# The first batch's block-diagonal keys of layer 0: mask products on GpSimd and VectorE in place of block DMAs

## Chip, core and metric

One core of a Trainium2 chip runs the whole program in one launch. The metric is the device time of one execution in microseconds (us). TensorE (PE in the profile) does matrix products, VectorE (DVE), ScalarE (ACT) and GpSimd (POOL) elementwise work, and SyncE (SP) issues most of the DMA transfers. Each engine runs its own stream of instructions in order, and the streams meet only at semaphores.

## The reference, cut to what matters

Two cross-attention layers on a batch of 8, with 256 queries, 77 keys, an embedding of 256 and 16 heads of 16.

```python
def layer0(value, key, query, mask):          # value = key = ctx_1024 (8, 77, 256), query = x (8, 256, 256)
    v = value.reshape(B, -1, 16, 16) @ wv     # the same 16x16 matrix for every head
    k = key.reshape(B, -1, 16, 16) @ wk
    q = query.reshape(B, -1, 16, 16) @ wq
    scores = einsum("bqhd,bkhd->bhqk", q, k)  # masked where mask == 0
    attn = softmax(scores / sqrt(256))
    out = einsum("bhqk,bkhd->bqhd", attn, v).reshape(B, S, E)
    x = layernorm(out @ w_out + b_out + query, g1, beta1)
    return layernorm(relu(x @ w_ff1 + b_ff1) @ w_ff2 + b_ff2 + x, g2, beta2)

def layer1(query, key, value, mask):          # query = layer0's result, key = value = ctx_1024
    q, k, v = heads(query @ W_Q.T), heads(key @ W_K.T), heads(value @ W_V.T)
    p = softmax(where(mask == 1, -1e9, q k^T / sqrt(16)))
    return layernorm(merge(p v) @ W_O.T + query, gamma, beta)
```

## The kernel before, in words

The loop runs over the 8 batches and is software-pipelined: body `i` does the first layer of batch `b = i`, the second layer of batch `p = i - 1`, and ends the second layer of batch `t = i - 2`. Each engine's order within a body is written out by hand; where it needs another engine's result it waits for a count on a semaphore.

Scores. For a layer there are four units (`UNITS`): two tiles of 128 queries (`qt`) by two halves of the embedding (`half`, 8 heads each). A unit's scores for 8 heads lie in two PSUM banks of 4 heads by 77 keys. Per bank, `scores` (L377) first adds the mask as a bf16 product (L394) and then multiplies the queries by the keys (L398 for layer 0, L374 for layer 1). So that one product gives the scores of four heads, the keys stand in a block-diagonal tile `k_bd`: partition rows belong to heads, and row group h holds the keys of its head in column block h and zeros elsewhere. The tile has two parts per half (`r` = 0 and 1): the high part of the keys (rounded to fp32r) and the low part (what the rounding left). In layer 0 the 128 partitions hold 64 rows of four heads twice, to go with the high and low part of the queries.

Making `k_bd[0]`. TensorE makes the keys (`keys`, L432, from `ctx_t` and the folded weight `g_bd`, L440) into `ring[2]`. ScalarE copies them to `k_s[:, 0]` as fp32r (`high_part`, L1023), VectorE subtracts to get `k_s[:, 1]` (`low_part`, L752). Then SyncE issues eight transfers (`keys_to_blocks`, L288), one for each group of 16 partitions, from `k_s` into the blocks on the diagonal of `k_bd`; each counts 16 on `k_bd_moved`. The zeros off the diagonal are written once, by GpSimd's memsets (L1201), before the first transfer. TensorE waits for `k_bd_moved` ahead of a batch's first scores (L387); ScalarE waits for it before it overwrites `k_s` (L1127).

Start of the program. SyncE issues all first loads in order, then waits for the memset and issues the eight block transfers of batch 0 (L321), then goes into the loop, where it loads the next batch's `x_t`, `ctx_t`, `mask0`, `ctx_ab`. ScalarE issues the first `x_t` and `ident`. VectorE makes `g_bd`, the bias, the low part of `x_t` (L750), the low keys, and then `wv_bd` (L781, for TensorE's fold of the value weight into the output weight, L563) and the columns of ones in `v_bd` (L786), and goes on to the row maxima (L794) and differences (L801) of the scores. GpSimd does the memsets, waits for the ones, makes the block values (L1174), and later the low part of `w2` (L1224) at the time when VectorE splits the second batch's `x_t`.

Of the kernel before, what the change touches and what calls it, by code (L numbers as in the profile page):

```python
# [28 lines left out]
F32 = mybir.dt.float32  # L29
# [3 lines left out]
ALU = mybir.AluOpType  # L33
# [3 lines left out]
P = 128  # L37
B = 8
S = 256
KEYS = 77  # L40
# [3 lines left out]
HD = E // HEADS  # L44
QT = S // P
EC = E // P
FC = FF // P
HH = HEADS // EC
UNITS = QT * EC
BANKS = 2  # L50
BH = HH // BANKS
# [3 lines left out]
SIDE = BH * HD  # L55
# [12 lines left out]
def build(nc, d, out):  # L68
    ctx = ExitStack()
    with ctx:  # L70
        def sb(name, shape, dt=F32):
            return ctx.enter_context(nc.sbuf_tensor(name, shape, dt))
# [4 lines left out]
        def sem(name):  # L77
            return ctx.enter_context(nc.semaphore(name))

        def pair(name):  # L80
            return [sem(f"{name}_l0"), sem(f"{name}_l1")]
# [2 lines left out]
        ident = sb("ident", [P, P])  # L84
        ident_b = sb("ident_b", [P, P], BF16)
        head_mask = sb("head_mask", [P, HH])
        v_mask = sb("v_mask", [P, 2, 2 * PAIRS, PW])
        cols = sb("cols", [P, 4 * EC + FC])
        rows = sb("rows", [P, 8, E])
# [38 lines left out]
        k_s = [sb("k_s0", [P, 2, EC, BANKS, KEYS], F32R), sb("k_s1", [P, 2, EC, KEYS], F32R)]  # L128
        k_bd = [sb(f"k_bd{n}", [P, 2, EC, HH, KEYS], F32R) for n in range(2)]
# [32 lines left out]

        ld_const = sem("ld_const")
        ld_fold = sem("ld_fold")
        ld_v_mask = sem("ld_v_mask")
        ld_wout = sem("ld_wout")
        ld_rows = sem("ld_rows")
# [36 lines left out]
        k_a_ready = pair("k_a_ready")  # L204
        k_b_ready = pair("k_b_ready")
        x_a_ready = sem("x_a_ready")
        x_b_ready = sem("x_b_ready")
        k_bd_zeroed = pair("k_bd_zeroed")
        k_bd_moved = pair("k_bd_moved")
        ctx_a_ready = sem("ctx_a_ready")  # L210
        ctx_b_ready = sem("ctx_b_ready")
# [60 lines left out]
        def later(b):  # L272

            return not (isinstance(b, int) and b == 0)
# [3 lines left out]
        def _(sp):  # L278
# [3 lines left out]
            def load_ctx_t(layer, b):  # L282
                sp.dma_start(ctx_t[layer][:], of_batch(d["ctx_t"], b)).then_inc(ld_ctx_t[layer], 16)

            def load_mask(layer, b):
                sp.dma_start(m_i[layer][:], of_batch(d["mask0" if layer == 0 else "mask1"], b)).then_inc(ld_mask[layer], 16)

            def keys_to_blocks(layer, b):  # L288

                sp.wait_ge(k_b_ready[layer], nth(b, 1))  # L290
                for r in range(HH):
                    rows = slice(r * HD, (r + 1) * HD)
                    if layer == 0:
                        h = r % BH
                        dst = k_bd[0][rows].rearrange("p r c (n h) k -> p (r c n) h k", n=BANKS)[:, :, h, :]
                        src = k_s[0][rows].rearrange("p r c n k -> p (r c n) k")
                    else:
                        dst = k_bd[1][rows].rearrange("p r c h k -> p (r c) h k")[:, :, r, :]
                        src = k_s[1][rows].rearrange("p r c k -> p (r c) k")
                    sp.dma_start(dst.bitcast(F32), src.bitcast(F32)).then_inc(k_bd_moved[layer], 16)  # L300
# [2 lines left out]
            sp.dma_start(wq_rep[:], d["wq_rep"]).then_inc(ld_fold, 16)  # L303
            sp.dma_start(head_mask[:], d["head_mask"]).then_inc(ld_fold, 16)
            load_ctx_t(0, 0)
            load_mask(0, 0)
            sp.dma_start(v_mask[:], d["v_mask"]).then_inc(ld_v_mask, 16)
            sp.dma_start(ctx_ab[:], of_batch(d["ctx_ab"], 0)).then_inc(ld_ctx_ab, 16)
# [8 lines left out]
            sp.dma_start(wo1[:], d["wo1"]).then_inc(ld_qo1w, 16)  # L317
            sp.dma_start(wk1[:], d["wk1"]).then_inc(ld_kv1w, 16)
            sp.dma_start(wv1[:], d["wv1"]).then_inc(ld_kv1w, 16)
            sp.wait_ge(k_bd_zeroed[0], 1)  # L320
            keys_to_blocks(0, 0)  # L321
            sp.wait_ge(k_bd_zeroed[1], 1)

            def body(i, b, p, t):
                if p is not None:
# [44 lines left out]
        def _(pe):  # L370
# [6 lines left out]
            def scores(layer, b, u, before):  # L377

                qt, half = u // EC, u % EC
                if u == 0:  # L380
                    if layer == 0:
                        pe.wait_ge(x_b_ready, nth(b, 2, 1))
                    pe.wait_ge(bias_ready[layer], nth(b, 1))
                if layer == 1 and qt == 0:
                    pe.wait_ge(q_b_ready, nth(b, EC, half))
                if u == 0:
                    pe.wait_ge(k_bd_moved[layer], 16 * HH * b + 16 * HH)  # L387
                for n in range(BANKS):

                    if before is not None:  # L390
                        pe.wait_ge(diff_ready[before[0]], nth(before[1], UNITS * BANKS, before[2] * BANKS + n))
                    o = p_s[:, n, 0:BH * KEYS]
                    bias = m_bias[layer][:, qt if layer else 0, :].unsqueeze(1).to_broadcast((P, BH, KEYS))
                    pe.matmul(o, ident_b[:], bias, start=True, stop=False)  # L394
                    tile, heads = slice(qt * P, (qt + 1) * P), slice(n * BH, (n + 1) * BH)
                    if layer == 0:
                        for r in range(2):
                            last = pe.matmul(o, x_s[:, n, half, tile], k_bd[0][:, r, half, heads, :], start=False, stop=(r == 1))  # L398
                    else:
                        last = products(o, lambda l: q_s[:, l, half, tile], lambda r: k_bd[1][:, r, half, heads, :],  # L400
                                        False, True)
                    last.then_inc(scores_mm[layer], 1)
# [333 lines left out]
        def _(dve):  # L736
# [9 lines left out]
            def low_x(b, n):  # L746
# [2 lines left out]
                dst = slice((1 - n) * SIDE, (2 - n) * SIDE)  # L749
                dve.tensor_tensor(x_s[dst, n], x_t[dst, n], x_s[dst, n].bitcast(F32), ALU.subtract).then_inc(x_b_ready, 1)  # L750

            def low_part(split, src, a_ready, count, done):  # L752

                dve.wait_ge(a_ready, count)
                dve.tensor_tensor(flat(split[:, 1]), src, flat(split[:, 0]).bitcast(F32), ALU.subtract).then_inc(done, 1)
# [21 lines left out]
            for n in range(BANKS):  # L777
                low_x(0, n)
            low_part(k_s[0], ring[2][:, 0:EC * BANKS * KEYS], k_a_ready[0], 1, k_b_ready[0])
            dve.wait_ge(ld_wout, 32)  # L780
            dve.tensor_tensor(wv_bd[:].rearrange("p (h c) -> p h c", h=HH), wv_rep[:].rearrange("p (h c) -> p h c", h=HH),  # L781
                              by_head, ALU.mult).then_inc(wv_bd_ready, 1)
# [222 lines left out]
        def _(act):  # L1005
# [56 lines left out]
            def body(i, b, p, t):  # L1062
# [61 lines left out]
                if p is not None:  # L1124
                    high_query(p, ring[0])
                if more(b):
                    act.wait_ge(k_bd_moved[0], 16 * HH * b + 16 * HH)  # L1127
                    high_part(k_s[0], ring[2][:, 0:EC * BANKS * KEYS], k_mm[0], nth(b + 1, 1), k_a_ready[0])
                if not later(b):
                    act.activation(w2_s[:, 0, FC // 2:], w2[:, FC // 2:], ACT.Copy).then_inc(w2_a_ready, 1)  # L1130
# [38 lines left out]

        @block.gpsimd  # L1170
        def _(pool):
            def block_values_0(b):
                pool.wait_ge(ld_ctx_ab, 16 * b + 16)
                pool.tensor_tensor(v_bd[0][:, :, :, 0:2 * HD], ctx_ab[:].rearrange("p a (j c) -> p a j c", c=2 * HD),  # L1174
                                   v_mask[:, :, :, 0:2 * HD], ALU.mult).then_inc(v_bd_ready[0], 1)
# [21 lines left out]
            pool.memset(neg_half[:], -0.5).then_inc(half_ready, 1)  # L1197
            pool.memset(eps[:], EPS).then_inc(half_ready, 1)
            pool.wait_ge(half_ready, 2)
            for layer in range(2):  # L1200
                pool.memset(k_bd[layer][:].bitcast(F32), 0.0).then_inc(k_bd_zeroed[layer], 1)  # L1201
            pool.wait_ge(ld_v_mask, 16)
            pool.wait_ge(ones_ready, 2)
            block_values_0(0)
# [139 lines left out]
```

## Time and profile before

| | us |
|---|---|
| median of 3 runs | 408.43 |
| lowest and highest | 408.04, 408.78 |
| the profiled execution | 406.19 |
| span of the core in it | 404.1 |

Busy shares of the span, by the profile's page: TensorE 89%, VectorE 64%, ScalarE 48%, GpSimd 40%. The page cuts the span into 40 slices of 10.1 us, and its digits are tenths of a slice. In TensorE's line the first three slices have 2, 0 and 7, the fifth 7, and nearly all later ones 9; the DMA digits of the first two are 7 and 9. The page's own mean of the granted clock is 0.966 of 2.4 GHz; 0.50 means 1.2 GHz. An engine's idle time is charged to what released the next instruction; it costs time only where that engine is the one that sets the end.

### The profile page before, as it was taken

To read this page: it belongs to the slowest core of one execution; us is meant where nothing else is said; L and a number is where in the kernel's file an instruction comes from. 1 tells how busy PE (TensorE), PEld (TensorE's weight loads), DVE (VectorE), ACT (ScalarE), POOL (GpSimd) and SP (SyncE) were. 2 spreads that over 40 slices of the span, in tenths; PEclk is the share of its full clock that TensorE was granted. 3 is DMA by queue.
4 is the path that set the end of the run, shared out by engine and by line. 5 is a ranking of instruction groups with operands and counts; after the bars stand their busy time and mean duration, and the time that the engine had idled before them with its cause. 6 is when DMAs were issued, how large, how long until landed. Compare 5 with 4: busy or idle time off the path is not lost.

```text
span 404.1 us, 8199 instructions
## 1 busy us (share of the span) xinstructions
PE 359.3 (89%) x2862; PEld 343.9 (85%) x2862; DVE 260.4 (64%) x618; ACT 192.9 (48%) x411; POOL 162.5 (40%) x165
## 2 busy tenths in 40 slices
PE   2077789998999999999999999999999999978782
PEld 2066789987999999999999999999999999977771
DVE  3058454686478956885688667884689566923574
ACT  2037236444735482648354745465545834470240
POOL 4204175006700493029502870079006920393051
PEclk9999579999999999999999999999999999998898
DMA  7940204011300214020402041102311110010001
GB/s 274 370 148 2 58 14 145 2 27 36 122 35 10 52 34 149 0 57 28 155 0 57 0 136 48 30 27 70 113 17 41 38 40 2 2 34 10 0 0 54
DMA packets 25652, 24.58 MB, mean 61 GB/s; under 512 B 16896, under 2 KB 18464, under 8 KB 25248
## 3 DMA queue, kind: packets, MB, share of 16 engines
q1 hardware_dynamic: 25344, 23.73, 20.0%
q10 hardware_dynamic: 288, 0.59, 0.4%
q8 instruction: 12, 0.20, 0.2%
q14 instruction: 8, 0.07, 0.0%
HBM read 18.42 MB, written 2.10 MB: 51 GB/s over the span
## 4 chain that ended last, share of the span: by engine, by line
issue 38%; PE 24%; POOL 23%; DVE 7%; DMA 3%; ACT 2%; SPq 2%; POOLq 1%; DVEq 0%; ACTq 0%
PE ring L374 9%; POOL h_s L1180 7%; POOL x_res L1192 4%; PE p_v L425 3%; POOL rstd L1186 2%; POOL x_res L1194 2%; POOL o_n L1192 2%; PE p_s L374 2%; DMA k_bd<-k_s 2%; PE p_t L412 2%; POOL x_n L1217 2%; POOL ctx_s L1229 2%; PE p_s L394 2%; POOL v_bd L1174 1%; DVE xhat L843 1%
## 5 line engine op out<-in xcount | busy, mean ns | idle before, releaser
L794 DVE TENSOR_REDUCE neg_max<-p_s 128x4 f32<-128x308 f32 x128 | 58.5, 476 | 57.7 <-PE p_s L398 53.7
L1184 POOL TENSOR_TENSOR var_eps<-mean_var,eps 128x2 f32<-128x2 f32 x23 | 4.5, 195 | 191.0 <-DVE mean_var L828 149.1
L1021 ACT ACTIVATE prob_t<-p_t 128x640 f32<-128x640 f32 x64 | 45.3, 708 | 71.1 <-PE p_t L413 70.7
L425 PE MATMUL p_v<-v_bd,prob_t 128*128 128x34 f32 x512 | 64.0, 270 | 1.8 <-ACT prob_t L1021 1.8
L425 PEld LDWEIGHTS p_v<-v_bd,prob_t 128*128 128x128 f32 x512 | 62.5, 191 | 3.3 <-ACT prob_t L1021 2.6
L1011 ACT ACTIVATE prob<-diff 128x512 f32<-128x512 f32 x64 | 40.9, 640 | 43.3 <-DVE diff L801 42.8
L801 DVE TENSOR_TENSOR diff<-p_s,neg_max 128x308 f32<-128x308 f32 x128 | 54.7, 469 | 0.1
L374 PE MATMUL ring<-w_s,h_s 128*128 128x256 f32 x384 | 51.6, 290 | 3.3 <-POOL h_s L1180 2.9
L394 PE MATMUL p_s<-m_bias,ident_b 128*128 128x308 bf16 x128 | 39.3, 307 | 17.0 <-DMA k_bd<-k_s 14.1
L374 PEld LDWEIGHTS ring<-w_s,h_s 128*128 128x128 f32 x384 | 47.6, 194 | 5.8 <-POOL h_s L1180 5.8
L374 PE MATMUL ring<-xn_s,w_s 128*128 128x256 f32 x384 | 49.6, 285 | 0.0
L374 PEld LDWEIGHTS ring<-xn_s,w_s 128*128 128x128 f32 x384 | 46.9, 190 | 0.1
L1180 POOL TENSOR_TENSOR h_s<-w,h_s 128x512 fp32r<-128x512 f32 x32 | 40.3, 1281 | 8.8 <-ACT w L1054 8.8
L374 PE MATMUL p_s<-k_bd,q_s 128*128 128x308 f32 x192 | 40.6, 339 | 0.0
L412 PE MATMUL p_t<-ident,prob 128*128 128x128 f32 x256 | 38.5, 273 | 0.0
L394 PEld LDWEIGHTS p_s<-m_bias,ident_b 128*128 128x128 bf16 x128 | 12.4, 97 | 24.9 <-issue 17.5
L1053 ACT ACTIVATE h_s<-ring,shift_cols 128x256 fp32r<-128x256 f32 x64 | 31.3, 489 | 4.5 <-PE ring L374 4.5
L398 PE MATMUL p_s<-k_bd,x_s 128*128 128x308 f32 x128 | 32.1, 363 | 0.0
L1054 ACT ACTIVATE w<-ring,shift_cols 128x256 f32<-128x256 f32 x64 | 31.7, 495 | 0.0
L412 PEld LDWEIGHTS p_t<-ident,prob 128*128 128x128 f32 x256 | 30.9, 141 | 0.4 <-ACT prob L1013 0.2
L428 PE MATMUL p_v<-v_bd,prob_t 128*128 128x136 f32 x128 | 30.6, 321 | 0.0
L1027 ACT ACTIVATE att_s<-ring 128x512 fp32r<-128x512 f32 x15 | 9.0, 598 | 45.1 <-PE ring L460 45.1
(101 smaller groups left out, 643.1 us busy)
## 6 DMA issues: line engine op xcount, KB each, us to landing
ctx_t<-in_ctx_t SPq DMA_DIRECT2D x16, 256.0 KB, 3.9
x_t<-in_x_t SPq DMA_DIRECT2D x7, 512.0 KB, 3.6
k_bd<-k_s SPq DMA_DIRECT2D x64, 38.5 KB, 2.2
ctx_ab<-in_ctx_ab SPq DMA_DIRECT2D x8, 256.0 KB, 4.0
w<-in_w SPq DMA_DIRECT2D x2, 1024.0 KB, 7.7
x_n<-in_x_n SPq DMA_DIRECT2D x8, 256.0 KB, 2.9
out<-o_n SPq DMA_DIRECT2D x7, 256.0 KB, 2.0
k_bd<-k_s SPq DMA_DIRECT2D x64, 19.2 KB, 1.9
```

What stands on the lines that cost most here:

```text
L374: last = pe.matmul(o, lhs(l), rhs(r), start=start and n == 0, stop=stop and n == 2)
L394: pe.matmul(o, ident_b[:], bias, start=True, stop=False)
L398: last = pe.matmul(o, x_s[:, n, half, tile], k_bd[0][:, r, half, heads, :], start=False, stop=(r == 1))
L412: pe.transpose(p_t[:, 0, j * P:(j + 1) * P], prob[:, j * P:(j + 1) * P], ident[:])
L425: pe.matmul(pv_all[:, half * PAIRS + j, :], prob_t[:, j * P:(j + 1) * P], v_bd[layer][:, 0, half * PAIRS + j, :], start=(half == 0 and j = ...
L794: dve.tensor_reduce(neg_max[:, n * BH:(n + 1) * BH], four[:, n], AX_X, ALU.max, negate=True)\
L801: dve.tensor_tensor(diff[:, n * BH:(n + 1) * BH], four[:, n], neg_max[:, n * BH:(n + 1) * BH].unsqueeze(2).to_broadcast((P, BH, KEYS)), AL ...
L1011: act.activation(prob[:, 0:HH * K_A].rearrange("p (h k) -> p h k", h=HH), diff[:, :, 0:K_A], ACT.Exp, scale=SCALE[layer])
L1021: act.activation(prob_t[:], pt_flat, ACT.Copy).then_inc(prob_t_ready[layer], 1)
L1053: act.activation(h_s[:, 0, f, :], z, ACT.Relu, bias=h_shift[:, f:f + 1])
L1054: act.activation(h_t[:, f, :], z, ACT.Relu, bias=h_shift[:, f:f + 1]).then_inc(h_ready, 1)
L1180: pool.tensor_tensor(h_s[:, 1, f], h_t[:, f], h_s[:, 0, f].bitcast(F32), ALU.subtract).then_inc(h_split, 1)
```

## The change

The first batch's `k_bd[0]` is no longer written by a memset and eight transfers. A new constant `side_mask` (128 partitions by 4 heads of a bank, 1 where the partition's row belongs to the head) is loaded by SyncE ahead of `mask0`. GpSimd multiplies the high keys of each half by it (two instructions, `first_high_keys`), VectorE the low keys (two, `first_low_keys`); each instruction writes all 616 columns of its part, zeros too. TensorE waits, for the units of the first query tile, for the counts of these products, half by half. From the second batch on the transfers write the same blocks as before, and their counts are lower by one batch.

```diff
--- before.py
+++ after.py
@@ -84,6 +84,7 @@
         ident = sb("ident", [P, P])
         ident_b = sb("ident_b", [P, P], BF16)
         head_mask = sb("head_mask", [P, HH])
+        side_mask = sb("side_mask", [P, BH])
         v_mask = sb("v_mask", [P, 2, 2 * PAIRS, PW])
         cols = sb("cols", [P, 4 * EC + FC])
         rows = sb("rows", [P, 8, E])
@@ -162,6 +163,7 @@
 
         ld_const = sem("ld_const")
         ld_fold = sem("ld_fold")
+        ld_side_mask = sem("ld_side_mask")
         ld_v_mask = sem("ld_v_mask")
         ld_wout = sem("ld_wout")
         ld_rows = sem("ld_rows")
@@ -205,7 +207,9 @@
         k_b_ready = pair("k_b_ready")
         x_a_ready = sem("x_a_ready")
         x_b_ready = sem("x_b_ready")
-        k_bd_zeroed = pair("k_bd_zeroed")
+        k_bd_zeroed = sem("k_bd_zeroed")
+        k_bd_first_hi = sem("k_bd_first_hi")
+        k_bd_first_lo = sem("k_bd_first_lo")
         k_bd_moved = pair("k_bd_moved")
         ctx_a_ready = sem("ctx_a_ready")
         ctx_b_ready = sem("ctx_b_ready")
@@ -303,6 +307,7 @@
             sp.dma_start(wq_rep[:], d["wq_rep"]).then_inc(ld_fold, 16)
             sp.dma_start(head_mask[:], d["head_mask"]).then_inc(ld_fold, 16)
             load_ctx_t(0, 0)
+            sp.dma_start(side_mask[:], d["side_mask"]).then_inc(ld_side_mask, 16)
             load_mask(0, 0)
             sp.dma_start(v_mask[:], d["v_mask"]).then_inc(ld_v_mask, 16)
             sp.dma_start(ctx_ab[:], of_batch(d["ctx_ab"], 0)).then_inc(ld_ctx_ab, 16)
@@ -317,9 +322,7 @@
             sp.dma_start(wo1[:], d["wo1"]).then_inc(ld_qo1w, 16)
             sp.dma_start(wk1[:], d["wk1"]).then_inc(ld_kv1w, 16)
             sp.dma_start(wv1[:], d["wv1"]).then_inc(ld_kv1w, 16)
-            sp.wait_ge(k_bd_zeroed[0], 1)
-            keys_to_blocks(0, 0)
-            sp.wait_ge(k_bd_zeroed[1], 1)
+            sp.wait_ge(k_bd_zeroed, 1)
 
             def body(i, b, p, t):
                 if p is not None:
@@ -383,8 +386,13 @@
                     pe.wait_ge(bias_ready[layer], nth(b, 1))
                 if layer == 1 and qt == 0:
                     pe.wait_ge(q_b_ready, nth(b, EC, half))
-                if u == 0:
-                    pe.wait_ge(k_bd_moved[layer], 16 * HH * b + 16 * HH)
+                if layer == 0 and not later(b):
+                    if qt == 0:
+                        pe.wait_ge(k_bd_first_hi, half + 1)
+                        pe.wait_ge(k_bd_first_lo, half + 1)
+                elif u == 0:
+
+                    pe.wait_ge(k_bd_moved[layer], 16 * HH * b + 16 * HH * layer)
                 for n in range(BANKS):
 
                     if before is not None:
@@ -749,6 +757,13 @@
                 dst = slice((1 - n) * SIDE, (2 - n) * SIDE)
                 dve.tensor_tensor(x_s[dst, n], x_t[dst, n], x_s[dst, n].bitcast(F32), ALU.subtract).then_inc(x_b_ready, 1)
 
+            def first_low_keys(c):
+
+                wide = (P, BANKS, BH, KEYS)
+                dve.tensor_tensor(k_bd[0][:, 1, c].rearrange("p (n h) k -> p n h k", n=BANKS),
+                                  k_s[0][:, 1, c].bitcast(F32).unsqueeze(2).to_broadcast(wide),
+                                  side_mask[:].unsqueeze(1).unsqueeze(3).to_broadcast(wide), ALU.mult).then_inc(k_bd_first_lo, 1)
+
             def low_part(split, src, a_ready, count, done):
 
                 dve.wait_ge(a_ready, count)
@@ -777,6 +792,10 @@
             for n in range(BANKS):
                 low_x(0, n)
             low_part(k_s[0], ring[2][:, 0:EC * BANKS * KEYS], k_a_ready[0], 1, k_b_ready[0])
+            dve.wait_ge(ld_side_mask, 16)
+            dve.wait_ge(k_b_ready[0], 1)
+            for c in range(EC):
+                first_low_keys(c)
             dve.wait_ge(ld_wout, 32)
             dve.tensor_tensor(wv_bd[:].rearrange("p (h c) -> p h c", h=HH), wv_rep[:].rearrange("p (h c) -> p h c", h=HH),
                               by_head, ALU.mult).then_inc(wv_bd_ready, 1)
@@ -1124,7 +1143,11 @@
                 if p is not None:
                     high_query(p, ring[0])
                 if more(b):
-                    act.wait_ge(k_bd_moved[0], 16 * HH * b + 16 * HH)
+                    if later(b):
+                        act.wait_ge(k_bd_moved[0], 16 * HH * b)
+                    else:
+                        act.wait_ge(k_bd_first_hi, EC)
+                        act.wait_ge(k_bd_first_lo, EC)
                     high_part(k_s[0], ring[2][:, 0:EC * BANKS * KEYS], k_mm[0], nth(b + 1, 1), k_a_ready[0])
                 if not later(b):
                     act.activation(w2_s[:, 0, FC // 2:], w2[:, FC // 2:], ACT.Copy).then_inc(w2_a_ready, 1)
@@ -1169,6 +1192,13 @@
 
         @block.gpsimd
         def _(pool):
+            def first_high_keys(c):
+
+                wide = (P, BANKS, BH, KEYS)
+                pool.tensor_tensor(k_bd[0][:, 0, c].rearrange("p (n h) k -> p n h k", n=BANKS),
+                                   k_s[0][:, 0, c].bitcast(F32).unsqueeze(2).to_broadcast(wide),
+                                   side_mask[:].unsqueeze(1).unsqueeze(3).to_broadcast(wide), ALU.mult).then_inc(k_bd_first_hi, 1)
+
             def block_values_0(b):
                 pool.wait_ge(ld_ctx_ab, 16 * b + 16)
                 pool.tensor_tensor(v_bd[0][:, :, :, 0:2 * HD], ctx_ab[:].rearrange("p a (j c) -> p a j c", c=2 * HD),
@@ -1197,8 +1227,11 @@
             pool.memset(neg_half[:], -0.5).then_inc(half_ready, 1)
             pool.memset(eps[:], EPS).then_inc(half_ready, 1)
             pool.wait_ge(half_ready, 2)
-            for layer in range(2):
-                pool.memset(k_bd[layer][:].bitcast(F32), 0.0).then_inc(k_bd_zeroed[layer], 1)
+            pool.memset(k_bd[1][:].bitcast(F32), 0.0).then_inc(k_bd_zeroed, 1)
+            pool.wait_ge(ld_side_mask, 16)
+            pool.wait_ge(k_a_ready[0], 1)
+            for c in range(EC):
+                first_high_keys(c)
             pool.wait_ge(ld_v_mask, 16)
             pool.wait_ge(ones_ready, 2)
             block_values_0(0)
@@ -1319,6 +1352,7 @@
         "mask1": by_batch(a["mask_BxSxS2_ik1"]),
         "ident": np.eye(P, dtype=np.float32),
         "head_mask": head_mask,
+        "side_mask": (row[:, None] % SIDE // HD == np.arange(BH)[None, :]).astype(np.float32),
         "v_mask": v_mask,
         "rows": np.broadcast_to(np.stack(row_vectors)[None], (P, 8, E)),
         "cols": np.concatenate(col_vectors, axis=1),
```

## Rows read from the trace of the kernel before

**Rows 1.** The page's head: the span and its instructions.

```profile
span 404.1 us, 8199 instructions
```

**Rows 2.** Waits, first 60 us: engine, line, releaser; total us, times, longest us.

```profile
PE p_s L394 <- DMA k_bd<-k_s: 14.1, 1, 14.1
```

**Rows 3.** Chain of waits, first 30 us: start us, us, what.

```profile
1.64 3.35 DMA head_mask<-in_head_mask
...
8.50 0.44 ACT k_s L1027
...
9.56 0.74 SPq L300
...
15.35 7.09 DMA k_bd<-k_s
...
22.57 0.42 PE p_s L394
```

**Rows 4.** Timeline, first 52 us: start, us, engine, line, operation; idle before, releaser.

```profile
8.96 0.48 DVE L755 TENSOR_TENSOR k_s<-ring,k_s 128x308 fp32r<-128x308 f32 x1 [0.86 <-ACT k_s L1027]
...
9.36 0.28 DVE L781 TENSOR_TENSOR wv_bd<-wv_rep,head_mask 128x128 f32<-128x128 f32 x1
9.55 0.26 DVE L786 COPY v_bd<-v_mask 128x32 f32<-128x32 f32 x2
...
9.96 1.18 POOL L1174 TENSOR_TENSOR v_bd<-ctx_ab,v_mask 128x512 f32<-128x512 f32 x1 [4.79 <-DVE v_bd L786]
...
23.61 0.48 DVE L794 TENSOR_REDUCE neg_max<-p_s 128x4 f32<-128x308 f32 x1 [13.79 <-PE p_s L398]
...
24.09 1.65 PE L563 MATMUL ring<-w_out,wv_bd 128*128 128x256 f32 x4
...
27.17 0.50 PE L522 MATMUL ring<-cols,w 128*128 128x1 f32 x4
```

**Rows 5.** Lines by form, GpSimd and VectorE: count, busy us, mean ns, idle before.

```profile
L1192 POOL TENSOR_TENSOR x_res<-xhat,rows 128x512 f32<-128x512 f32 x16 | 21.0, 1311 | 0.8 <-DVE xhat L843 0.8
...
L1224 POOL TENSOR_TENSOR w_s<-w,w_s 128x1024 fp32r<-128x1024 f32 x2 | 4.7, 2352 | 20.2 <-ACT w_s L1117 19.8 <-ACT w_s L1130 0.4
...
L755 DVE TENSOR_TENSOR xn_s<-ring,xn_s 128x512 fp32r<-128x512 f32 x16 | 10.9, 679 | 3.2 <-ACT xn_s L1027 2.3
...
L755 DVE TENSOR_TENSOR k_s<-ring,k_s 128x308 fp32r<-128x308 f32 x8 | 3.8, 470 | 0.9 <-ACT k_s L1027 0.9
...
L781 DVE TENSOR_TENSOR wv_bd<-wv_rep,head_mask 128x128 f32<-128x128 f32 x1 | 0.3, 282 | 0.0
```

**Rows 6.** Timeline, 34 to 42 us, and 76 to 84 us for the last.

```profile
35.44 2.37 POOL L1224 TENSOR_TENSOR w_s<-w,w_s 128x1024 fp32r<-128x1024 f32 x1 [19.81 <-ACT w_s L1117]
...
36.34 4.78 DVE L750 TENSOR_TENSOR x_s<-x_t,x_s 64x512 fp32r<-64x512 f32 x2 [0.75 <-ACT x_s L1033]
...
38.24 2.34 POOL L1224 TENSOR_TENSOR w_s<-w,w_s 128x1024 fp32r<-128x1024 f32 x1 [0.43 <-ACT w_s L1130]
...
78.92 1.41 DVE L750 TENSOR_TENSOR x_s<-x_t,x_s 64x512 fp32r<-64x512 f32 x2 [0.96 <-ACT x_s L1033]
```

**Rows 7.** DMA issues of the first 60 us: KB each, median us to landing.

```profile
rows<-in_rows SPq DMA_DIRECT2D x1, 1024.0 KB, 7.6
...
x_t<-in_x_t SPq DMA_DIRECT2D x1, 512.0 KB, 7.1
...
wv<-in_wv SPq DMA_DIRECT2D x1, 256.0 KB, 11.2
```

**Rows 8.** Windows: length; busy us of PE, PEld, DVE, ACT, POOL; clock; DMA share; GB/s.

```profile
39.00:56.07 17.07, 11.84 (x54) 11.69 (x55) 10.16 (x18) 3.32 (x7) 7.62 (x8) 0.50 0.16 34
41.86:49.80 7.94, 7.84 (x36) 7.72 (x36) 2.79 (x9) 2.43 (x5) 0.41 (x2) 0.50 0.33 69
```

**Rows 9.** Windows of line 374 alone: length; PE, PEld busy; clock; DMA; GB/s.

```profile
41.86:49.80 7.94, 2.90 (x12) 2.63 (x12) 0.50 0.33 69
66.00:71.00 5.00, 2.73 (x23) 2.55 (x23) 1.00 0.24 68
```

## The prediction

> **What bounds the kernel now.** I read the page first: a span of 404.1 us in an execution of 406.19 us, TensorE busy for most of it except in the first slices of the busy digits [rows 1]. The steady loop repeats unchanged by the edit, so I went to the start. The list of waits of the first 60 us has one large wait of TensorE: its first score instruction, the bias product of line 394, waits 14.1 us for the transfers that write `k_bd` [rows 2]. The chain of waits of the first 30 us shows why [rows 3]: ScalarE writes the high part of the keys at 8.50 (0.44 us), VectorE the low part, SyncE issues eight transfers from 9.56 on, the last has been issued by 15.35 and lands after 7.09 us, and TensorE starts at 22.57. The timeline of the same stretch shows that nothing else of the path is late: VectorE's low keys start at 8.96, GpSimd has been idle since 5.2 (4.79 us before 9.96), the memsets of `k_bd` behind it, and VectorE's next work of the path, the first maximum, waits 13.79 us and starts at 23.61 [rows 4]. All later work hangs on these scores by semaphores, none on the time of day, unless a load lands late. So the gain is the distance by which the first scores and the first maximum come forward, less what is late next.
>
> **What goes.** The eight block transfers of batch 0 and their wait. SyncE gets through its queue some 6 us sooner (9.56 to 15.95), so the loads for the second batch are issued from about 10.0 instead of about 16.0. One of the two equal memsets on GpSimd goes too; it lies before 5.2, and GpSimd has nothing to do from there until 9.0, so I count it at nothing.
>
> **What is added on SyncE.** One small load, `side_mask`, put ahead of `mask0`. Every issue behind it is about 0.45 us later. The nearest row is `head_mask`, also a small one: 3.35 us from its issue to its landing [rows 3]. Issued near 2.6, `side_mask` lands near 6.0, and with the slowest preload's 11.2 us it would land at 13.8 [rows 7]; I take 6.0, as it is ahead of the large loads. The later `mask0` can hold up VectorE's bias, but VectorE idles 0.86 us before the low keys [rows 4], which hides a delay of 0.45. So nothing is added.
>
> **What is added on GpSimd.** Two products over 616 elements per partition (2 banks x 4 heads x 77 keys), `first_high_keys`. Rows of the same engine and kind, two inputs in SBUF: 1024 elements 2.352 us, 512 elements 1.19 to 1.311 us [rows 4, 5]. That is 2.3 to 2.5 ns an element with next to no fixed part, so 616 elements take 1.42 to 1.57; I take 1.5, as the broadcast form (1.311) is the nearest. They start when the high keys are there, 8.94 plus about 0.07: the first runs 9.0 to 10.5, the second would run to 12.0. The lower bound is 1.42 each. For the upper bound I take twice the row, 3.0 each, as the mask is read with one value for 77 elements, and no GpSimd row has that. The Trainium skill, GPSIMD Engine Reference, section 3.1 "Elementwise", gives about 2.6 cycles for an element of such a product; by it, at the 1.2 GHz that its overview names, a product would take about 1.33 us, an estimate, and the pair would be done some 0.3 us sooner than by my rows.
>
> **What is added on VectorE.** Two products of 616 elements, `first_low_keys`. Its rows: 512 elements 0.679, 308 elements 0.470, so 1.02 ns an element and 0.155 fixed; the head mask product, whose mask is broadcast in just this way, has 128 elements and 0.282, on the same line [rows 5]. So 0.79 each alone. But they have both inputs in SBUF, and GpSimd is at work then. What that does is seen once in the trace: at 36.34 VectorE splits `x_t`, two instructions that take 1.41 us later and 4.78 us here, while GpSimd subtracts in `w2_s` from 35.44 for 2.37 and from 38.24 for 2.34 [rows 6]. VectorE waits until GpSimd has ended. GpSimd itself is not slower (2.37 and 2.34, as the mean of the form). The low keys' own subtraction reads PSUM and one SBUF tile; I take it as free of this and done at 9.44. So the first low product stands from 9.5 on, behind the first high product.
>
> There are two orders from there, and I can't tell them apart by rows. (a) VectorE gets in between the two GpSimd products: low one at 10.5 to 11.1, the second high one is pushed to about 12.4, low two to 13.05. TensorE starts at about 11.2, `wv_bd` and the two copies of ones follow (0.28 and 0.26, rows 4, with 0.1 of overlap each as there) and VectorE is free at 13.45 for the first maximum. That is 10.15 before 23.61. (b) GpSimd runs both products through: low one ends at 12.05 + 0.65 = 12.7, TensorE starts at 12.8, the first maximum follows TensorE by 1.04 as now (22.57 to 23.61) at 13.8; VectorE has done low two, `wv_bd` and the copies by 13.75. That is 9.8. In (a) the maximum of the second bank needs no wait of its own, which gives 0.25 more, 10.4. I take 10.1, between them. The row that speaks for (a) is the first `x_s` instruction: GpSimd ended at 37.81, began again at 38.24, and VectorE got through about there [rows 6]; but that gap was one of a wait. The Trainium skill, SBUF — State Buffer, section "Who interferes with whom", makes the shared port an exclusive lock for the whole instruction and says that issue order decides who blocks; by that rule low one, standing since 9.5, goes ahead of the second high product, and the result is (a); the stretched `x_s` rows agree with the lock.
>
> **What is queued behind.** On VectorE, behind the two low products: `wv_bd`, for which TensorE's four fold products wait. They started at 24.09 [rows 4] and now could at 13.4 to 14.5; `wv_bd` is there by 13.7, in time. Behind it the copies of ones, for which GpSimd's `block_values_0` waits: it ran at 9.96 for 1.18 [rows 4], and comes to about 14 to 15.2. TensorE's first value product asks for it only after the first column of line 522, which ran at 27.17 [rows 4] and comes to 17.1. Nothing is late there. For ScalarE the new wait in the loop's first body (on the two counts of products) is over long before it is reached.
>
> **What could be late next: the loads.** All preloads are issued ahead of the first block transfer, by 9.56, and the slowest took 11.2 us, so they are all there by 20.8; `rows`, wanted first (line 522 at 27.17 - 10.1 = 17.1), took 7.6 [rows 7] and was issued some 3.5 us before the block transfers, so it is there near 13.6. `w2` is wanted by ScalarE about 1.1 before GpSimd's 35.44 [rows 6], now near 24.2, and lands by 20.8. The second batch's `x_t` took 7.1 [rows 7] from 16.0, so 23.1, and ScalarE wants it about 1.1 before VectorE's 36.34 [rows 6], now near 25.1. Even at its old landing it is in time, and it is issued 6 us sooner with 1024 pieces of 308 bytes less in the queues. So no load takes the place of the wait.
>
> **The later collision stays.** GpSimd's `w2_s` and VectorE's `x_s` hang on ScalarE, which moves with the rest, so their meeting at 36 to 41 moves too and costs as much. With it stays TensorE's idle stretch of 3.5 us (until 41.86), after which the granted clock is 0.50, the 1.2 GHz level, from 39.00 to 56.07, with 11.84 us of TensorE's work in it [rows 8]. Line 374 shows the price: 12 matmuls in 2.90 us there, 23 in 2.73 at the 2.4 GHz level, 242 against 119 ns [rows 9]. So this stretch costs up to 5.9 us. Where the clock falls and rises against the work may shift; each us of it more or less is worth half a us. I expect about the same.
>
> **Sum.** 406.19 - 10.1 = 396.1 for an execution like the profiled one. The profiled one lies 2.24 below the median of the timed runs (408.43, 408.04 to 408.78); the shift is the same for both, so 408.43 - 10.1 = 398.3 us.
>
> **Rivals.**
> 1. The products on GpSimd take twice the row (3.0 each). High one ends at 12.0, high two at 15.1, the low ones with it, the first maximum comes at 16.25 to 16.9: a gain of 7.4 to 6.7, 401.4 us. For it: 77-fold reads of one value on GpSimd have no row. Against: on VectorE broadcasting costs nothing, and GpSimd's rows over broadcast vectors (1.311) are hardly longer than others.
> 2. The two engines don't hinder each other here. Low products 9.5 to 11.0, TensorE starts behind high one at 10.6, first maximum at 11.64: a gain of 12.0, 396.5 us. Against it are the `x_s` rows.
> 3. The start moves, and the idle stretch near 39 falls so that the clock does not drop, or much less: up to 5.9 more, 392.4 us. For it: TensorE works until 38.3, so the idle time is short. Against: nothing in the edit shortens it.
> 4. Slower: the clock. After the same idle stretch TensorE stays at 1.2 GHz for three more such stretches instead of rising at 56. That is 3 x 11.84 = 35.5 us of work at the low level, half of it lost, 408.43 - 10.1 + 17.8 = 416 us. It decides from 20.2 us of extra TensorE work at the low level on, since half of it must exceed 10.1. For it: TensorE was busy for 7.84 of the 7.94 us after 41.86 and the clock stayed at 0.50 all the same [rows 8]. Against: the work that ended it (the same products and line 374's stream) comes again in the same order.
> 5. The edit doesn't bring it: some absolute time, such as a load, holds the work from 24 to 36 in place. No change, 408.4 us. It would need `x_t` to land at 35, 12 us after its present landing.
>
> **How the numbers follow.** The forecast, with both orders, 0.68 (its own range 397.3 to 399.3); rival 1 0.11, rival 2 0.09, rival 3 0.07, rival 4 0.03, rival 5 0.02. The range reaches over rivals 1 and 2, whose unknown costs are its bounds, with 0.2 to 0.7 us for the measurement and the clock's steps: 395.8 to 401.6. Faster by over 0.2% (0.8 us, about what a measurement can tell from no change) 0.95, within it 0.02, slower 0.03.
>
> **What would show it.** Timeline: GpSimd's two products of 616 elements start near 9.0 and take 1.5 each; VectorE's first takes far over 0.79 (from 9.5 on). If the first low product ends near 11.1 it was order (a), near 12.7 order (b), near 10.3 rival 2. TensorE's first score product starts between 11.2 and 12.8, the first maximum at 13.4 to 13.8. The wait on `k_bd` transfers is gone from the first 60 us, no load stands in its place in the list of waits, `x_s` is again stretched (near 26 to 31), and the granted clock is again 0.50 for some 17 us from near 29. The prediction is wrong if a load or a count holds TensorE between 14 and 30, if the GpSimd products take over 2 us, or if the low stretch of the clock is much longer or shorter.

## The result, and the profile after

The changed kernel takes 395.11 us (median of 4 runs, 394.86 to 395.22) against 408.49 us (408.04 to 408.78) in the same comparison: ratio 0.9681, 95% interval 0.9652 to 0.9709. That is 13.4 us faster. 10.1 were forecast, and the time lies 0.7 below the range. Two later comparisons of the unchanged pair gave 0.9698 (0.9664 to 0.9732) and 0.9693 (0.9663 to 0.9723), 12.4 and 12.6 us. The profiled execution took 395.17 us with a span of 393.1, so the two profiled executions differ by 11.0 us only. Where the other two come from is the subject of the experiments.

The chain of waits of the changed kernel from its start (start, length, what) takes the place of the chain of before [rows 3]:

```profile
1.64 3.05 DMA head_mask<-in_head_mask
...
8.21 0.44 ACT k_s L1046
...
8.67 0.49 DVE k_s L770
...
9.25 2.54 DVE k_bd L763 x2
...
12.32 0.29 DVE wv_bd L800
```

No transfer stands between the keys and the scores, and VectorE carries the chain. Its timeline (start, length, engine, line, operation, idle before) has the lines that answer to [rows 4]:

```profile
8.78 2.95 POOL L1198 TENSOR_TENSOR k_bd<-k_s,side_mask 128x616 fp32r<-128x616 f32 x2 [5.71 <-ACT k_s L1046]
9.25 3.14 DVE L763 TENSOR_TENSOR k_bd<-k_s,side_mask 128x616 fp32r<-128x616 f32 x2
...
10.80 0.41 PE L402 MATMUL p_s<-m_bias,ident_b 128*128 128x308 bf16 x1 [2.63 <-DVE k_bd L763]
...
12.32 0.28 DVE L800 TENSOR_TENSOR wv_bd<-wv_rep,head_mask 128x128 f32<-128x128 f32 x1
...
12.52 0.26 DVE L805 COPY v_bd<-v_mask 128x32 f32<-128x32 f32 x2
...
12.81 0.86 DVE L813 TENSOR_REDUCE neg_max<-p_s 128x4 f32<-128x308 f32 x2
...
24.35 2.37 POOL L1257 TENSOR_TENSOR w_s<-w,w_s 128x1024 fp32r<-128x1024 f32 x1 [6.32 <-ACT w_s L1136]
...
25.25 4.78 DVE L758 TENSOR_TENSOR x_s<-x_t,x_s 64x512 fp32r<-64x512 f32 x2 [0.75 <-ACT x_s L1052]
```

The first scores start at 10.80 instead of 22.57, 11.77 sooner; the first maximum at 12.81 instead of 23.61, 10.80 sooner. The collision of [rows 6] is there again, with the same 4.78 us, 11.09 sooner, and behind it the low stretch of the clock, with TensorE's work of [rows 8] (length, busy us of PE, PEld, DVE, ACT, POOL, clock, DMA share, GB/s):

```profile
28.05:45.05 17.00, 11.90 (x55) 11.75 (x56) 10.03 (x18) 3.33 (x7) 7.55 (x8) 0.50 0.19 34
```

In the list of waits of the first 60 us (engine, line, releaser; total, times, longest), the wait of [rows 2] has shrunk to what VectorE leaves of it, and no load of the second batch holds TensorE:

```profile
PE p_s L402 <- DVE k_bd L763: 2.6, 1, 2.6
```

The two products of each engine, one by one (shortest, median, longest in ns, first and last start):

```profile
L1198 POOL TENSOR_TENSOR k_bd<-k_s,side_mask x2: 1218/1498/1777, 8.8 to 10.0; 128x616 fp32r<-128x616 f32 x2
```

```profile
L763 DVE TENSOR_TENSOR k_bd<-k_s,side_mask x2: 1405/1610/1814, 9.3 to 10.6; 128x616 fp32r<-128x616 f32 x2
```

Read together: GpSimd's first product runs alone, 8.78 to 10.0, 1.22 us. VectorE's first stands from 9.25 and ends 0.65 after it, at 10.65. GpSimd's second, started at 10.0, takes 1.78, about 0.56 more. VectorE's second stands behind it until 12.4. This is order (a) of the prediction.

### The profile page after: what moved, and what is told of

Read it like the earlier page. It is cut to its first block, busy times and chain, and to the rows that moved or that the text cites. A ratio compares the mean times of both kernels' runs of the same rounds, so it can differ in the third digit from the quotient of the medians.

```text
span 393.1 us, 8198 instructions
## 1 busy us (share of the span) xinstructions
PE 359.3 (91%) x2862; PEld 343.5 (87%) x2862; DVE 264.2 (67%) x620; ACT 193.2 (49%) x411; POOL 163.5 (42%) x166
## 4 chain that ended last, share of the span: by engine, by line
issue 39%; PE 24%; POOL 24%; DVE 7%; ACT 2%; POOLq 1%; DMA 1%; DVEq 0%; SPq 0%
PE ring L377 9%; POOL h_s L1210 7%; POOL x_res L1222 4%; PE p_v L433 4%; POOL rstd L1216 2%; POOL x_res L1224 2%; POOL o_n L1222 2%; PE p_s L377 2%; PE p_t L420 2%; POOL x_n L1250 2%; POOL ctx_s L1262 2%; POOL v_bd L1204 2%; DVE xhat L862 1%; PE p_s L402 1%; PE p_v L436 1%
## 5 line engine op out<-in xcount | busy, mean ns | idle before, releaser
L420 PE MATMUL p_t<-ident,prob 128*128 128x128 f32 x256 | 38.5, 273 | 0.0
L377 PEld LDWEIGHTS p_s<-k_bd,q_s 128*128 128x128 f32 x192 | 30.2, 191 | 0.2
## 6 DMA issues: line engine op xcount, KB each, us to landing
k_bd<-k_s SPq DMA_DIRECT2D x56, 38.5 KB, 2.2
```

Of the source, the lines that this page charges most:

```text
L377: last = pe.matmul(o, lhs(l), rhs(r), start=start and n == 0, stop=stop and n == 2)
L420: pe.transpose(p_t[:, 0, j * P:(j + 1) * P], prob[:, j * P:(j + 1) * P], ident[:])
```

## The experiments

The question was why the medians differ by 12.4 to 13.4 us where the first two profiles differ by 11.0 and the working said 10.1. Theory A: the landing of the block transfers differs between executions of the kernel before, and its first profile had an early one. Theory B: the granted clock makes the difference. A job below is a set of kernels timed on one chip with the kernel before beside them; the ratios are to that. A second question was what VectorE and GpSimd cost each other.

**The kernel before, unchanged, three more profiles** (`before_again`, `before_p2`, `before_p3`).

> The kernel before, unchanged, profiled again. The change was expected to bring 10.1 us; the two profiled executions differ by 11.0 (406.19 to 395.17), the medians by 13.4 (408.49 to 395.11). Theory A: the 2.3 us between the profiled execution of before and its own median are in the landing of the last block transfer, behind the loads in the DMA queues; a new profile near 408.4 then has the first scores at about 24.8 instead of 22.57 and everything behind shifted by the same. Theory B: they are in the clock, as a longer stretch at 0.50; a new profile near 408.4 then has the first scores at 22.6 and 20.5 instead of 17.07 us at 0.50 or a stretch more. In both a time of 408 to 409, ratio 1.00.

> The kernel before once more, for its profile: the start of the first scores and the span. Theory A: span = start + 381.5 within 0.8, the start between 22.3 and 26, and away from 22.57 as often as not. Theory B: the start stays within 0.5 of 22.57 or 24.22 and the span differs from that by more than a us through the stretch at 0.50.

> As the run before it, a further profile of the kernel before: the same two expectations. With it there are five profiles of kernels whose start hangs on landings behind the loads, to put the start beside the span.

Measured: 407.73 us (12 runs, 406.18 to 408.89; ratio 1.0, 0.9983 to 1.0018), and single runs of 408.04 and 408.94. TensorE's first score product in the timeline of each, in that order:

```profile
24.22 0.41 PE L394 MATMUL p_s<-m_bias,ident_b 128*128 128x308 bf16 x1 [15.22 <-DMA k_bd<-k_s]
```

```profile
25.21 0.42 PE L394 MATMUL p_s<-m_bias,ident_b 128*128 128x308 bf16 x1 [17.02 <-DMA k_bd<-k_s]
```

```profile
25.71 0.42 PE L394 MATMUL p_s<-m_bias,ident_b 128*128 128x308 bf16 x1 [17.47 <-DMA k_bd<-k_s]
```

With the 22.57 of [rows 3] the four starts spread over 3.1 us. The spans were 404.1, 405.2, 406.1 and 406.8, so a span is its start plus 381.5, 381.0, 380.9 and 381.1. The start explains the spans to 0.6 us. The clock doesn't: the latest execution had the better clock in the stretch after the start. A window of the first profile and of the last, in the columns of [rows 8]:

```profile
35.00:60.00 25.00, 18.71 (x111) 18.07 (x110) 14.55 (x23) 9.42 (x20) 13.32 (x10) 0.66 0.13 28
```

```profile
35.00:60.00 25.00, 17.68 (x111) 16.91 (x110) 17.27 (x27) 10.37 (x19) 10.53 (x8) 0.76 0.12 24
```

The two windows stand at the same time and so hold different work; 25 us from 12.43 behind each start, the clock is 0.66 and 0.73. The timed executions agree: in the job of `before_again`, five executions of the kernel before with the same mean clock of 0.964 took 405.70 to 409.40 us, and the six at 0.979 took 406.32 to 408.50.

The chain of waits of the last profile shows what made it late:

```profile
8.23 1.65 SPq L317
...
9.93 0.71 SPq L318
...
11.46 0.74 SPq L300
...
14.88 2.43 SPq L300
...
18.00 7.58 DMA k_bd<-k_s
```

Its low keys were ready as early as any (their subtraction started at 8.74, against 8.96 in the first profile), but SyncE was still issuing preloads: one issue took 1.65 us instead of 0.45, the first block transfer was issued at 11.46 instead of 9.56, and one of the eight took 2.43. One long issue among the eight stands in every profile of this kernel: 1.74 us in the first, 2.68, 2.68 and 2.43 in the others. The issue of the last of the eight began at 15.35, 17.04, 17.71 and 18.00, and its landing took 7.09, 7.04, 7.37 and 7.58 us. Of the 3.1 us by which the starts differ, 2.65 are in SyncE's issues and 0.5 in the landing. So theory A holds for the kernel before, with the issues as its larger part, and theory B falls as the main cause.

**The changed kernel, held back by a load** (`wait_loads`).

```diff
                     if qt == 0:
+                        pe.wait_ge(ld_kv1w, 32)
                         pe.wait_ge(k_bd_first_hi, half + 1)
```

> The changed kernel, with TensorE's first scores waiting also for the last preload (landed at about 20.2 before, so the scores start near 20 to 21.5 instead of 10.8). If the gain is nothing but the start of the scores, the time rises by the shift, one for one: 395.1 + 9.2 to 10.7 = 404.3 to 405.8. Theory A (landings differ between executions) expects its executions to spread by a us or more and to lie off what the profile shows; theory B expects them to spread as those of the changed kernel, 0.4 us. If more than the start counts (the transfers themselves, a load), the time stays below 403.

Measured: 406.01 us (10 runs, 405.24 to 406.84), ratio 0.9956 (0.9941 to 0.9971). The preload landed later than I expected, and the scores started at 23.18:

```profile
23.18 0.42 PE L403 MATMUL p_s<-m_bias,ident_b 128*128 128x308 bf16 x1 [14.90 <-DMA wv<-in_wv]
```

Start plus 381.7 is its span of 404.9. Against the changed kernel the first maximum is 11.4 us later (24.22 to 12.81) and the span 11.8. The kernel without any block transfer for batch 0, started as late as the kernel before, is as slow as a kernel before that starts there would be (start plus 380.9 to 381.5): the gain is the start of the scores. The executions spread by 1.6 us, more than the 0.36 of the first four of the changed kernel, as theory A expects where a landing sets the start; but see `after_again`.

**The block transfers ahead of the large loads** (`blocks_first`), in the kernel before.

```diff
+            sp.wait_ge(k_bd_zeroed[0], 1)
+            keys_to_blocks(0, 0)
             sp.dma_start(w1[:], d["w1"]).then_inc(ld_w1, 16)
...
-            sp.wait_ge(k_bd_zeroed[0], 1)
-            keys_to_blocks(0, 0)
             sp.wait_ge(k_bd_zeroed[1], 1)
```

> The kernel before, with the eight block transfers of batch 0 issued ahead of the loads of w1, rows, x_n, w2, wq1, wo1, wk1 and wv1. If the transfers were late because they stood behind these loads, the last lands about 2.3 us after its issue near 15, the first scores start near 17.3 and the time falls by 5.3 in the profile (to about 401 in an execution like the first profiled one), and by 7 in the median under theory A, to 401.5, as the landing no longer hangs on the loads. If the transfers are slow in themselves (1024 pieces of 308 bytes), the scores start at 20 or later and the gain is under 2.5: 406 or more. A load that comes too late for the work behind would show in the list of waits.

Measured: 400.81 us (4 runs, 399.86 to 401.63), ratio 0.9835 (0.9808 to 0.9863), 7.0 below the kernel before of its job, as theory A had it. The time from issue to landing of the transfers (shortest, median, longest), first in the kernel before, then here:

```profile
DMA to landing us min/median/max: 7.1/9.3/10.6
```

```profile
DMA to landing us min/median/max: 2.2/2.3/2.3
```

```profile
16.38 0.41 PE L394 MATMUL p_s<-m_bias,ident_b 128*128 128x308 bf16 x1 [8.04 <-DMA k_bd<-k_s]
```

So the transfers were slow through what stood ahead of them: 9.3 against 2.3 us. Start plus 381.5 is again the span (397.9). The scores started 0.9 us sooner than expected (16.38, not 17.3). The loads issued behind the blocks come late: GpSimd waits 11.6 us for `rows` and TensorE 1.2, and the price of that is small. The longest of the eight issues was 0.74 us here. This splits the change: taking the transfers out from behind the loads brings 7.0 us, and making the blocks by products instead of eight issues and a landing brings another 5.1 (400.81 to the changed kernel's 395.69 in another job) or 5.5 (to 395.31 for `all_dve` in the same job).

**All four products on VectorE** (`all_dve`). GpSimd's two are moved, in the order high, low, high, low.

```diff
             for c in range(EC):
+                first_high_keys(c)
                 first_low_keys(c)
```

> The changed kernel with all four products on VectorE, none on GpSimd. In the changed kernel the pair on VectorE took 3.14 us for 1.58 of work, beside GpSimd. If the two engines take turns on a lock, this costs nothing: four products at 0.79 one after the other from 9.25 on, first scores near 10.8, the first maximum free at 12.4 + 0.55, time 395.1 +- 0.5. If they had worked side by side in part, this is slower by up to 1 us, 396.

Measured: 395.31 us (6 runs, 394.59 to 397.52), ratio 0.9704 (0.9678 to 0.9729). VectorE's four took 0.80 each:

```profile
L763 DVE TENSOR_TENSOR k_bd<-k_s,side_mask x2: 796/796/796, 10.1 to 11.6; 128x616 fp32r<-128x616 f32 x2
```

The first scores started at 11.07, the first maximum at 12.76 (10.80 and 12.81 with GpSimd). Work of 2.4 to 3.0 us on GpSimd beside 1.6 us on VectorE is worth no more than 3.2 us on VectorE alone: for these instructions the two engines take turns.

**The high blocks on ScalarE** (`act_high`, again as `act_high_b`). GpSimd makes nothing; TensorE waits for all four copies.

```diff
+            for h in range(BH):
+                act.activation(k_bd[0][:, 0].rearrange("p c (n h) k -> p (c n) h k", n=BANKS)[:, :, h, :],
+                               k_s[0][:, 0].bitcast(F32).rearrange("p c n k -> p (c n) k"), ACT.Copy,
+                               scale=side_mask[:, h:h + 1]).then_inc(k_bd_first_hi, 1)
```

> The changed kernel with the high blocks made on ScalarE, four copies of 308 elements with the mask column as scale (0.43 us each by its row for this size), the low ones on VectorE as they are, nothing on GpSimd. If the 3.14 us of VectorE's pair are a lock taken by GpSimd, they fall to 1.52 and VectorE is free 1.6 us sooner; TensorE's first product stays near 10.8, as ScalarE ends near 10.6, the first maximum comes 1.04 after it, at 11.9 instead of 12.8, and the time falls by 0.9: 394.3. If VectorE's time was its own (the broadcast operands), it stays at 3.1 and the time at 395.1.

> The kernel with the high blocks on ScalarE in four wide copies, once more. VectorE's pair took 1.51 us beside it and 3.14 beside GpSimd, and the first maximum came at 12.02 instead of 12.81 to 12.96; the medians were 394.51 and 395.69 in one job. If this is the lock's price, it is again 0.8 to 1.0 below the changed kernel of this job; if the difference was the clock's, it vanishes.

Measured: 394.51 us (6 runs, 393.71 to 396.31), ratio 0.9669 (0.9639 to 0.9700), and 394.78 (6 runs, 394.00 to 395.26), 0.9672 (0.9641 to 0.9702). The timeline of the first:

```profile
8.85 1.88 ACT L1082 ACTIVATE k_bd<-k_s,side_mask 128x308 fp32r<-128x308 f32 x4
9.37 1.51 DVE L763 TENSOR_TENSOR k_bd<-k_s,side_mask 128x616 fp32r<-128x616 f32 x2
...
12.02 0.48 DVE L813 TENSOR_REDUCE neg_max<-p_s 128x4 f32<-128x308 f32 x1 [0.76 <-PE p_s L406]
```

VectorE's pair falls from 3.14 to 1.51 us, so the 1.6 us were GpSimd's doing and not the broadcast mask's. The copies took 0.54 and not 0.43, and the first maximum comes at 12.02 instead of 12.81 to 12.96. In both jobs the median is below the changed kernel's (394.51 to 395.69, 394.78 to 395.49), by 1.2 and 0.7, with intervals that overlap. The spans of the profiled executions don't show it (394.4 and 393.4, the changed kernel's 394.3 and 393.2). It gets to the first maximum sooner, and by the medians it is probably the better kernel, but that is not shown.

**The same, half by half** (`act_halves`): eight copies of 154 elements, TensorE waits for the first four.

```diff
-            for h in range(BH):
-                act.activation(k_bd[0][:, 0]...[:, :, h, :], k_s[0][:, 0]..., ACT.Copy, scale=side_mask[:, h:h + 1])
+            for c in range(EC):
+                for h in range(BH):
+                    act.activation(k_bd[0][:, 0, c]...[:, :, h, :], k_s[0][:, 0, c]..., ACT.Copy, scale=side_mask[:, h:h + 1])
```

> The kernel with the high blocks on ScalarE, now half by half: eight copies of 154 elements, and TensorE waits for the first four alone. By the row for 154 elements, 0.30 us, four take 1.2, so the first scores start near 10.3 instead of 10.98, and the first maximum comes at 11.4 instead of 12.02: 0.6 to 0.7 sooner than with the four wide copies, 393.9. But ScalarE has 0.5 us more work; if its table or the small copies cost more than 0.35 each, there is nothing in it. The clock moves an execution by about a us, so this may not be told apart from the run beside it.

Measured: 394.71 us (6 runs, 393.76 to 396.21), ratio 0.9672 (0.9639 to 0.9705). The scores start at 10.43 and the first maximum comes at 11.46, as expected, but the median stands with the wide copies' 394.78 and not at 393.9. The copies of 154 elements took 0.41 us and not 0.30, over the 0.35 from which nothing was expected of them. The half us can't be seen in the times.

**The changed kernel again** (`after_again`, `after_c`).

> The changed kernel, unchanged, on the chip of the runs beside it. In five profiles so far (before 404.1 and 405.2, after 393.1, loads waited for 404.9, blocks first 397.9) the span is the start of TensorE's first score product plus 381.0 to 382.3 us. Theory A (what differs between executions of before is the landing of the transfers) expects this kernel, whose start hangs on early small loads alone, to spread by half or less of what before spreads in the same job (3.7 us over 21 executions so far). Theory B (the clock alone) expects the same spread as before. Time 395.1 to 396, ratio 0.968 to 0.970.

> The changed kernel once more, beside the two others: 395.1 to 395.8. Its start of the first scores 10.8 to 11.0 (two profiles so far), against 22.57, 24.22, 25.21 and 25.71 of the kernel before; what remains of spread lies in the stretch at 0.50.

Measured: 395.69 us (6 runs, 394.66 to 397.24) and 395.49 (6 runs, 395.17 to 395.60), in jobs where the kernel before spread over 405.22 to 409.59 and 406.08 to 410.00. The starts were 10.96 and 10.84. The spread of the first is 2.6 against 4.4 us, more than the half that theory A wanted; that of the second is 0.4 against 3.9. So theory A is not all of it. Two more things differ between executions. The first is TensorE's pace in the first microseconds of the scores. Two profiles with early starts, the changed kernel and `all_dve`, have the same product of line 402, the first of the second unit, at almost the same time, at two speeds:

```profile
14.49 0.30 PE L402 MATMUL p_s<-m_bias,ident_b 128*128 128x308 bf16 x1
```

```profile
14.53 0.47 PE L402 MATMUL p_s<-m_bias,ident_b 128*128 128x308 bf16 x1
```

The granted clock of the rows doesn't tell them apart: around these products it reads 1.00, the 2.4 GHz level, in both.

```profile
14.00:15.00 1.00, 1.00 (x7) 0.62 (x6) 0.44 (x2) 0.46 (x1) 0.10 (x1) 1.00 1.01 404
```

```profile
14.00:15.00 1.00, 1.00 (x4) 0.61 (x4) 0.40 (x2) 0.50 (x1) 0.06 (x1) 1.00 1.02 424
```

From the first score product to the first transposes of `att` the changed kernel took 20.0, 21.0 and 20.7 us in its three profiles, and the kernel before 19.3, 20.4, 20.3 and 20.3. That is about a us in either kernel, which no start explains. I have not tested what sets the moment at which the products become faster.

The second is the granted clock behind that. From these transposes to the end of the span, the four profiles with a mean clock of 0.974 to 0.979 took 360.6 to 360.9 us, and the nine with 0.963 to 0.968 took 361.3 to 363.1. In the kernel before the two offset each other: the profile with the fast first stretch (19.3) had the lower clock (0.966) and 362.2 us behind it, the other three 20.3 to 20.4 and about 360.6. So theory B is good for one to two us in either kernel; it does not make the 12.

## Why the prediction was wrong

- **What goes, and that the start of the scores is the gain.** Held. In the six profiles whose start lies between 16.4 and 25.7 the span is start plus 380.9 to 381.7. In the seven with a start of 10.4 to 11.1 it is start plus 381.6 to 383.9. In the changed kernel 1.0 us of this is VectorE, busy behind the start; but the three profiles with the high blocks on ScalarE don't have that and lie at 382.7 to 383.9, so the rest is TensorE's pace and the clock, as above, and not fully accounted for. No load took the wait's place (rival 5 is out). It was nearer than the prediction had it: SyncE's issues slowed here too (one of 1.58 us), the second batch's `x_t` was issued at 11.56 and not near 10.0, took 11.3 us to land and not 7.1, and was there about 1 us before ScalarE wanted it at 24.17. The wait in `wait_loads` gave the gain back.
- **The sum's base is the step that failed.** "The profiled one lies 2.24 below the median of the timed runs; the shift is the same for both." It is not. The median of 408.43 had been printed beside the profile of 406.19, and most of the 2.24 us between them were in the very wait that the change takes away: the start of 22.57 was the earliest of four, the executions of 408.04 and 408.94 us started at 25.21 and 25.71, and the mean of the four is 24.4. With the mean first maximum of before, 25.5 (23.61, 25.25, 26.25, 26.75), and of after, 12.9 (12.81, 12.96, 12.85), the shift is 12.6 us where 10.1 were forecast, and the two later comparisons measured 12.4 and 12.6. The term was mis-sized by about 1.9 us through this, and the range had no room for it: it held the unknown costs of the products, and 0.2 to 0.7 for the measurement, but nothing for issues and a landing behind large loads that differ between executions.
- **GpSimd's products.** 1.5 us were taken, 1.22 measured for the one that ran undisturbed; below my lower bound of 1.42, and with it the scores came at 10.80 and not at 11.2. The estimate of 1.33 that the prediction works out from the figure of the Trainium skill, GPSIMD Engine Reference, section 3.1 "Elementwise", is nearer than my rows were, and the trace's 1.22 is still below it. Rival 1 (3.0 us each) is out: one value read 77 times cost GpSimd nothing here.
- **VectorE's products and the order.** 0.79 each was right (0.80 measured alone), 0.65 behind GpSimd's end was right, and of the two orders it was (a). What (a) gave, 10.15 to 10.4, was 10.8 by the first maximum and 11.1 by the first differences in the first pair of profiles; of this 0.3 is that the keys came sooner in that execution (8.67 instead of 8.96), and most of the rest the shorter product on GpSimd. The Trainium skill, SBUF — State Buffer, section "Who interferes with whom", had the shared port as an exclusive lock for a whole instruction, given by issue order; the trace agrees, with VectorE's first product (1.41 us beside GpSimd, 0.80 without) ahead of GpSimd's second (1.78 us instead of 1.22). Rival 2 (no hindrance) is out.
- **What is queued behind.** Held, and it is the 1.0 us between the 11.8 by which the scores moved and the 10.8 by which the first maximum moved: VectorE gets to it only after the second low product, `wv_bd` and the ones.
- **The later collision and the clock.** The collision stayed at 4.78 us, and the low stretch at 17.0 us with 11.90 us of TensorE's work in it, against 11.84 before; rivals 3 and 4 did not come. The clock and TensorE's first pace move an execution by one to two us, more than the 0.2 to 0.7 that the range had for them together with the measurement.

So the mechanism was right and the size was not: 10.1 forecast, 12.4 to 13.4 measured. Of the 2.3 to 3.3 us between them some 1.9 are the base and 0.3 the faster product on GpSimd; the rest lies within what the executions differ by.

## What to carry to other kernels

A wait on a DMA that stands behind other DMAs can differ from execution to execution (here its end lay between 22.57 and 25.71 us), and a profile shows one of them. Where the profiled execution lies off the median, ask first whether the difference is in the wait that the change removes; then it belongs to the gain. Small work handed to DMA was not free at the start of this program, behind 4.4 MB of loads: elementwise products took 3 us for what took 13 to 17, and moving the transfers ahead of the loads alone brought 7.0 of the 12.4 us. GpSimd and VectorE beside each other, with two SBUF inputs each, took turns (VectorE's pair 3.14 us instead of 1.51); ScalarE's copies beside VectorE left its pair at 1.51.

## What was not expected of the hardware

- Eight transfers of 38.5 KB took 9.3 us (median; 8.2 to 9.1 in the other three profiles) from issue to landing behind the preloads (4.4 MB from `w1` to `wv1`) and 2.3 us ahead of them, and the issue itself was slowed: one of the eight took 1.74 to 2.68 us instead of 0.60 in all four profiles, and one preload 1.65 us instead of 0.45 in the latest.
- A product of 616 elements by a broadcast mask took 1.22 us on GpSimd, as long as products of 512 elements elsewhere in the same kernel (1.18 and 1.31) [rows 4, 5].
- ScalarE's copy of 308 elements into blocks, with a scale column, took 0.54 us, against 0.43 for the plain copy of as many out of PSUM.
